# Seven-product Strassen for queries, keys and values in an eight-core attention and gated-FFN kernel

## The diff under test

Values, queries and keys are each made by the seven-product scheme: the seven left operands are the four-quarter sums of the token matrix, now kept in SBUF for all eight pairs (`xsA`, 112 KB of each partition), the right operands are seven sums of the weight's quarters, made high and low on ScalarE and VectorE. Values are then 8 x 7 products of 12 matmuls of 256 columns, queries and keys 8 x 7 products of 12 matmuls of 512 columns. Partial results are added on VectorE between the products of a group. Values and queries are written to DRAM and loaded again for attention. The low parts of the token sums are made by GpSimd, four operations for each pair. The seven early weight units share one load buffer and one sum buffer, where they had two and one; the loads of the output weight `wof` are issued once the last matmul of keys has ended. Cut to its core:

```diff
+    v_d = nc.dram_tensor("v_scr", [NT, 128, 2, DQ], FP16)
+    q_d = nc.dram_tensor("q_scr", [NT, 128, 2, 2, 2, 128], FP16)
...
+    xsA = place("xsA", [128, 8, 2, 7, 4, 128], FP16, at=at(0))
+    kT = (place("kT_hi", [128, KQ, T], FP16, at=at(112)), place("kT_lo", [128, KQ, T], FP16, at=at(128)))
...
+    sfp = place("sfp", [128, 4, 512], F32, at=at(R3 + 24))
+    a21 = place("a21", [128, 512], F32, at=at(R3 + 32))
+    vtmp = [place(f"vtmp{i}", [128, 3, 256], F32, at=at(R3 + 34 + 3 * i)) for i in range(2)]
+    vw = (place("vw_hi", [128, 7, 4, 256], FP16, at=at(R3 + 40)), place("vw_lo", [128, 7, 4, 256], FP16, at=at(R3 + 54)))
+    wqf = [place(f"wqf{i}", [128, KD, 256], F32, at=at(o)) for i, o in enumerate((112, R3 + 14))]
+    wqx = [place(f"wqx{i}", [128, 4, 128], F32, at=at(o)) for i, o in enumerate((120, R3 + 22))]
+    wqs = [(place(f"wqs_hi{i}", [128, 7, 4, 128], FP16, at=at(o)), place(f"wqs_lo{i}", [128, 7, 4, 128], FP16, at=at(o + 7)))
+           for i, o in enumerate((122, R3, R3 + 24))]
+    qst = place("qst", [128, 2, 4, 2, 2, 128], FP16, at=at(R3 + 38))
+    qkt = place("qkt", [128, 3, 512], F32, at=at(R3 + 46))
+    vtk = place("vtk", [128, NT, 2, DQ], FP16, at=at(64))
+    qb = [place(f"qb{i}", [128, 2, 2, 2, 128], FP16, at=at(96 + 2 * i)) for i in range(3)]
...
+    SORD = [1, 5, 2, 6, 7, 3, 4]
...
+    def unit_bufs(u):
+        return (pb[0], tbuf[0]) if u < NEARLY else (pb[1 + u % 2], tbuf[1 + u % 2])
...
+        def xs_spill(z):
+            sy.wait_ge(on["ev_lo_e"], z + 1)
+            sy.wait_ge(on["ev_lo_o"], z + 1)
+            sy.wait_ge(on["sum_lo"], 4 * (z + 1))
+            sy.dma_start(out=xs_d.ap()[z], in_=xsA[:, z ^ 4]).then_inc(on[f"dZ{z % 2}"], 16)
+        def v_spill(z):
+            sy.wait_ge(on["v_l"], z + 1)
             for h in range(2):
...
+                sy.dma_start(out=v_d.ap()[z + 8 * h], in_=vst[z % 2][:, :, h * 512:(h + 1) * 512]).then_inc(on[f"dVs{z % 2}"], 16)
...
+        def q_spill(n):
+            p, g = divmod(n, 2)
+            sy.wait_ge(on["qk_l"], 4 * (n + 1))
+            for h in range(2):
+                dst = q_d.ap()[4 * g + 8 * h:4 * g + 8 * h + 4, :, p].rearrange("z p l a n -> p z (l a n)")
+                sy.dma_start(out=dst, in_=qst[:, h].rearrange("p z l a n -> p z (l a n)")).then_inc(on["dQs"], 16)
+        def q_load(i):
+            if i >= NT:
+                return
+            if i >= 3:
+                sy.wait_ge(on["sc_mm"], groups_to(i - 3))
+            sy.dma_start(out=qb[i % 3], in_=q_d.ap()[i]).then_inc(on[f"dQt{i % 3}"], 16)
...
+        for n in range(NQK):
+            if n < 4:
+                q_spill(n)
+            if n in (0, 2):
+                wq_load(n // 2 + 2)
+            if n == NQK - 1:
+                sy.wait_ge(on["qk_mm"], NPROD * (NQK - 1))
+                for z in range(2):
+                    sy.wait_ge(on[f"dZ{z}"], 16 * NP // 2)
+                    sy.wait_ge(on[f"dVs{z}"], 32 * NP // 2)
+                sy.wait_ge(on["dQs"], 128)
+                for i in range(3):
+                    q_load(i)
+                for h in range(2):
+                    sy.dma_start(out=vtk[:, 8 * h:8 * h + 8],
+                                 in_=v_d.ap()[8 * h:8 * h + 8].rearrange("t p l n -> p t l n")).then_inc(on[f"dVl{h}"], 16)
+            if n < NEARLY:
+                unit_store(n)
...
+        sy.wait_ge(on["qk_mm"], NPROD * NQK)
         for hw in range(KQ):
             sy.dma_start(out=wof[hw], in_=wo_r[:, hw]).then_inc(on["dWo"], 16)
...
     def gpsimd_program(gp):
         for z in range(NP):
...
+            gp.wait_ge(on["sum_hi"], z + 1)
+            for s in range(4):
+                gp.tensor_tensor(xsA[:, z ^ 4, 1, 3 + s].rearrange("p c n -> p (c n)"), sfp[:, s],
+                                 xsA[:, z ^ 4, 0, 3 + s].rearrange("p c n -> p (c n)"), ALU.subtract).then_inc(on["sum_lo"], 1)
         def prep_load(u):
-            if u >= 2:
+            gp.dma_start(out=unit_bufs(u)[0], in_=wprep_d.ap()[u]).then_inc(loaded(u)[0], 16)
+        gp.wait_ge(on["v_mm"], NPROD * NP)
+        for u in range(NEARLY):
+            if u:
+                gp.wait_ge(*stored(u - 1))
+            prep_load(u)
+        gp.wait_ge(on["dZ0"], 16 * NP // 2)
+        gp.wait_ge(on["dZ1"], 16 * NP // 2)
+        gp.wait_ge(on["qk_mm"], NPROD * NQK)
+        for u in range(NEARLY, NUNIT):
+            if u >= NEARLY + 2:
                 gp.wait_ge(*stored(u - 2))
...
             prep_load(u)
...
+        def v_product(z, idx):
+            pr = SORD[idx]
+            b = {1: 0, 2: 0, 5: 2, 3: 2}.get(pr, 1 + 2 * (z % 2))
+            if z == 0:
+                te.wait_ge(on["vw_lo"], idx + 1)
+            if pr == 1:
+                te.wait_ge(on["ev_lo_e"], z + 1)
+                if z:
+                    te.wait_ge(on["v_c11l"], z)
+            elif pr == 5:
+                te.wait_ge(on["sum_lo"], 4 * (z + 1))
+                if z:
+                    te.wait_ge(on["v_c12"], z)
+            elif pr == 2:
+                te.wait_ge(on["v_s1"], z + 1)
+            elif pr == 6 and z >= 2:
+                te.wait_ge(on["v_c21"], z - 1)
+            elif pr == 7:
+                te.wait_ge(on["v_u2"], z + 1)
+            elif pr == 3:
+                te.wait_ge(on["v_s15"], z + 1)
+            elif pr == 4:
+                te.wait_ge(on["ev_lo_o"], z + 1)
+                te.wait_ge(on["v_c22"], z + 1)
+            a = [xsA[:, z ^ 4, hl, LEFT[pr]] for hl in range(2)]
+            w = [vw[hl][:, pr - 1] for hl in range(2)]
+            for kc in range(4):
+                for q, (x_, w_) in enumerate(three([a[0][:, kc], a[1][:, kc]], [w[0][:, kc], w[1][:, kc]])):
+                    ins = mm(bank(b)[:, 0:256], x_, w_, pr in (1, 5, 6) and kc == 0 and q == 0, kc == 3 and q == 2, shared=True)
             ins.then_inc(on["v_mm"], 1)
...
+        def qk_product(n, idx):
+            pr = SORD[idx]
+            p, g = divmod(n, 2)
+            banks = qk_banks(n)
+            b = banks[{1: 0, 2: 0, 6: 1, 7: 1, 4: 1, 5: 2, 3: 2}[pr]]
+            if n == 0 and pr == 1:
+                te.wait_ge(on["ev_lo_o"], NP)
+            if g == 0:
+                te.wait_ge(on["wq_lo"], NPROD * p + idx + 1)
+            if pr == 1 and n == 1:
+                te.wait_ge(on["v_c11l"], NP)
+            elif pr == 5 and n == 1:
+                te.wait_ge(on["v_c12"], NP)
+            elif pr == 1 and n >= 2:
+                te.wait_ge(on["qk_l"], 4 * (n - 2) + 1)
+            elif pr == 5 and n >= 2:
+                te.wait_ge(on["qk_c12"], n - 1)
+            elif pr == 6 and n >= 2:
+                te.wait_ge(on["qk_c21"], n - 1)
+            elif pr == 2:
+                te.wait_ge(on["qk_s1"], n + 1)
+            elif pr == 7:
+                te.wait_ge(on["qk_u2"], n + 1)
+            elif pr == 3:
+                te.wait_ge(on["qk_s15"], n + 1)
+            elif pr == 4:
+                te.wait_ge(on["qk_c22"], n + 1)
+            z0 = 4 - 4 * g
+            a = [xsA[:, z0:z0 + 4, hl, LEFT[pr]] for hl in range(2)]
+            w = [wq_set(p)[hl][:, pr - 1] for hl in range(2)]
+            for kc in range(4):
+                for q, (w_, x_) in enumerate(three([w[0][:, kc], w[1][:, kc]], [a[0][:, :, kc], a[1][:, :, kc]])):
+                    ins = mm(bank(b), w_, x_, pr in (1, 5, 6) and kc == 0 and q == 0, kc == 3 and q == 2, shared=True)
+            ins.then_inc(on["qk_mm"], 1)
...
+        def weight_lo(dst, src, hi, lo, count):
+            ve.wait_ge(on[hi], count)
+            ve.scalar_tensor_tensor(dst[1], src, SA, dst[0], ALU.mult, ALU.subtract).then_inc(on[lo], 1)
+        def weight_part(part, f, x_, dst, w, hi, lo, made, base, xbase):
+            b11, b12, b21, b22 = (quarter(f, o, w) for o in range(4))
+            def to(pr):
+                return [d[:, pr - 1] for d in dst]
+            if part == 0:
+                ve.tensor_tensor(x_, b12, b11, ALU.subtract).then_inc(on[made], 1)
+                weight_lo(to(1), b11, hi, lo, base + 1)
+                weight_lo(to(5), x_, hi, lo, base + 2)
+                ve.wait_ge(on[lo], base + 2)
+            elif part == 1:
+                ve.tensor_tensor(x_, b22, x_, ALU.subtract).then_inc(on[made], 1)
+                ve.tensor_tensor(b12, b22, b12, ALU.subtract).then_inc(on[made], 1)
+                weight_lo(to(2), b21, hi, lo, base + 3)
+                weight_lo(to(6), x_, hi, lo, base + 4)
+                ve.wait_ge(on[lo], base + 4)
+            else:
+                weight_lo(to(7), b12, hi, lo, base + 5)
+                ve.tensor_tensor(x_, b21, x_, ALU.subtract).then_inc(on[made], 1)
+                weight_lo(to(3), b22, hi, lo, base + 6)
+                weight_lo(to(4), x_, hi, lo, base + 7)
...
+        def sums(z):
+            p11, p12, p22 = psC[:, 0:512], psC[:, 512:1024], psB[:, 512:1024]
+            ve.wait_ge(on["ev_a21"], z + 1)
+            if z:
+                ve.wait_ge(on["sum_lo"], 4 * z)
```

(196 more changed lines are left out.)

430 lines of the change are left out of this document (177 added, 253 removed), and 3 rows, old and new, of the table names.

## The program it belongs to

```python
xn = layernorm(x)                                  # x [8, 2048, 1024]
q, k, v = split(einsum('bnd,ed->bne', xn, w_qkv))  # 512 wide each
sim = einsum('bid,bjd->bij', q, k) * 512 ** -0.5   # causal mask
s = einsum('bij,bjd->bid', softmax(sim), v) @ w_out.T + b_out
h = silu(xn @ (w_gate / 127).T) * (xn @ (w_up / 127).T)   # 3072 wide
x = x + s * silu(h @ (w_down / 127).T)
```

## Baseline

| | before |
|---|---|
| median of runs | 1498.57 us |
| profiled execution, its time | 1490.86 us |
| its span (slowest core) | 1489.2 us |
| spans of the eight cores | 1480.2 to 1489.2 us |
| mean granted TensorE clock, by core | 0.983 to 0.991 of full |
| TensorE busy | 1421.3 us, 95% of the span |
| VectorE busy | 725.8 us, 49% |
| ScalarE busy | 333.7 us, 22% |
| GpSimd busy | 91.7 us, 6% |
| chain that ended last | TensorE 89%, DMA 3%, VectorE 3% |

### Profiler output for the unedited kernel

How to read it: one execution, slowest core, us unless ns; L and a number is a source line. 1 busy time by engine, 2 the same in 40 slices (tenths; PEclk the granted TensorE clock), 3 DMA queues, 4 the chain that set the end, 5 groups by cost and what they waited for, 6 DMA issues and landing times.

```text
span 1489.2 us, 26738 instructions; the slowest of 8 cores (1480.2 to 1489.2 us)
## 1 busy us (share of the span) xinstructions
PE 1421.3 (95%) x10515; PEld 969.5 (65%) x10515; DVE 725.8 (49%) x1019; ACT 333.7 (22%) x426; POOL 91.7 (6%) x174
## 2 busy tenths in 40 slices
PE   3889999979989999999999999999999999999997
PEld 2444444436556667788854888844888845888843
DVE  6777233334434443366633557523566623566613
ACT  3644111122111111122210223210223201222200
POOL 0112000000000000000002100002000002000002
PEclk7989999989999999999999999999999999999999
DMA  6543766544699896844477744478644479644444
GB/s 212 179 172 142 156 172 167 158 97 125 189 149 219 218 218 197 310 158 155 144 254 233 241 149 156 142 256 252 227 145 154 145 253 274 206 152 147 156 128 141
DMA packets 116860, 273.53 MB, mean 184 GB/s; under 512 B 41217, under 2 KB 49665, under 8 KB 113410
## 3 DMA queue, kind: packets, MB, share of 16 engines
q1 hardware_dynamic: 100962, 198.41, 43.3%
q0 software_dynamic: 15776, 73.41, 18.5%
HBM read 218.24 MB, written 64.49 MB: 190 GB/s over the span
## 4 chain that ended last, share of the span: by engine, by line
PE 89%; DMA 3%; DVE 3%; issue 2%; ACT 1%; POOL 1%; DVEq 0%; ACTq 0%; POOLq 0%; SPq 0%
PE ps L423 89%; DMA xs_scr<-s_sp 2%; DMA pT_lo<-prow_lo 1%; DVE s_sp L733 1%; PE ps L431 0%; DMA xt<-x 0%; DVE st L690 0%; DVE st L691 0%; DVE wo_lo L843 0%; POOL xs_scr L372 0%; POOL xs_scr L374 0%; ACT xnsc L1031 0%; ACT xnT_hi L1011 0%; DVE stl L835 0%; DVE s_fp L725 0%
## 5 line engine op out<-in xcount | busy, mean ns | idle before, releaser
L423 PE MATMUL ps<-xs,ring 128*128 128x256 f16 x5376 | 587.5, 273 | 0.0
L423 PEld LDWEIGHTS ps<-xs,ring 128*128 128x128 f16 x5376 | 526.1, 98 | 61.7
L423 PE MATMUL ps<-ring,hA_hi 128*128 128x512 f16 x672 | 254.7, 379 | 0.0
L423 PE MATMUL ps<-ring,hA_lo 128*128 128x512 f16 x672 | 254.7, 379 | 0.0
L423 PEld LDWEIGHTS ps<-ring,hA_lo 128*128 128x128 f16 x672 | 65.7, 98 | 79.0
L423 PEld LDWEIGHTS ps<-ring,hA_hi 128*128 128x128 f16 x672 | 65.7, 98 | 78.8
L423 PE MATMUL ps<-pT_hi,v_hi 128*128 128x128 f16 x544 | 93.7, 221 | 13.7 <-DMA pT_lo<-prow_lo 7.4
L423 PE MATMUL ps<-xnT_hi,wqh 128*128 128x512 f16 x256 | 97.0, 379 | 0.0
L423 PE MATMUL ps<-xnT_lo,wqh 128*128 128x512 f16 x256 | 97.0, 379 | 0.0
L423 PE MATMUL ps<-xnT_hi,wql 128*128 128x512 f16 x256 | 97.0, 379 | 0.0
L423 PE MATMUL ps<-pT_lo,v_hi 128*128 128x128 f16 x544 | 93.8, 221 | 0.0
(11 more groups left out here) (134 smaller groups left out, 1525.3 us busy)
## 6 DMA issues: line engine op xcount, KB each, us to landing
ring<-wst_scr SPq DMA_DIRECT2D x252, 512.0 KB, 3.6
pb<-wprep POOLq DMA_DIRECT2D x18, 1024.0 KB, 9.2
wst_scr<-tb SPq DMA_DIRECT2D x72, 256.0 KB, 4.1
xs<-xs_scr POOLq DMA_DIRECT2D x8, 1792.0 KB, 12.1
wst_scr<-pb SPq DMA_DIRECT2D x54, 256.0 KB, 2.8
xt<-x SPq DMA_DIRECT2D x16, 512.0 KB, 5.9
xs_scr<-s_sp POOLq DMA_DIRECT2D x16, 512.0 KB, 4.3
sscr<-stl SPq DMA_DIRECT2D x16, 512.0 KB, 5.8
```

Source lines behind the costliest of these rows:

```text
L423: return te.matmul(out, lhsT, rhs, start=start, stop=stop, skip_group_check=shared)
```

## On the chip

The edit cost 3.9% of the run time.

The changed kernel is slower: 1554.22 us (median of four runs, 1549.18 to 1559.88), and the ratio to the kernel before is 1.0389, 95% interval 1.034 to 1.0439. On another chip, as a control beside the experiments, the ratio was 1.0345 (1.0282 to 1.0407). Ratios leave out executions in which the cores of a die ran at a clearly lower granted clock and took some per cent longer, as the one of 1721.03 us of the kernel before. The profiled execution took 1551.52 us, its span is 1549.9 us on core 4; the spans of the eight cores run from 1532.3 to 1549.9 us.

The account below looks back on a forecast made before the run. TensorE was taken to bound queries and keys, but not the first stage. Queries and keys 6, first stage 0 and attention's start 6 made about 12 us more than some 1495 us: 1507 us, range 1479 to 1533 us.

Parts of the forecast that it names:

- Start of attention, given 6 us: Attention's start: output weight's loads, 4.9 us each, begin at the end of the keys' matmuls, softmax 1 behind them; 6 us more.
- First stage, forecast to come out even: Values stage, 147.6 us, not bound by TensorE: smaller matmuls and less spill against added VectorE work; change put at 0.
- The sum of work: First stage: value matmuls fall from 83 to 73 us, mostly hidden; VectorE gains value weights, some 13 us, and query weights, 7.5 us.
- the alternation between TensorE and VectorE inside a pair: First stage: a ping-pong inside each pair, counted within a stage expected to come out even.
- the prediction's own strongest way to slower: Ping-pong costs 3 us in each of eight pairs, late sums 2 us per query/key group: about 1545 us; over 2% slower: 0.15.
- Queries and keys, forecast at 172 us: Second stage, bound by TensorE: matmuls fall to 145.2 us, waits and delays added; about 172 us, 6 us more.
- The waits between products 6 and 7: Queries and keys: product 7 waits until VectorE has read product 6 from the same bank; about 1.1 us, eight times, 9 us.
- The delays by clumped weight sums and the single unit buffer: Queries and keys, behind groups 0, 2, 4: eleven sums, a weight unit and the single load buffer; 18 us.
- The rest, forecast unchanged: FFN and rest of attention: no term of their own in the sum 6 + 0 + 6.
- the expected gain: Matmuls removed: 20.6 us in queries and keys; values from 83 to 73 us, mostly hidden. All waits hidden: about 1470 us.

## Looking back

### Why the prediction was wrong

**The outcome and its main cause.** The prediction was 1507 us, no change, with a range of 1479 to 1533 us; measured were 1554.22 us and a ratio of 1.0389. Almost half of the loss, 29.2 of 60.7 us, lies in one place, the start of attention, between the first score matmul and the first output projection. There TensorE waits 34.4 us, where it waited 6.4, for a softmax that stands on ScalarE behind the output weight, and the output weight comes late because the 4 MB of values that went to DRAM come back just ahead of it, in the same queue. Loading the output weight earlier, and nothing else, took that wait away and brought the stretch from 42 to 46 us to 16 to 26 us, with a ratio of 1.0231; but there the stage ahead ran at a lower granted clock and covered part of the loads. With the other two causes undone as well the stretch took 31 to 33 us. Those two were each undone alone: two ScalarE steps swapped in the first stage took it from 164 to 167 us to 150 to 156, ratio 1.0218; the weight sums of the second stage spread out took its 14.4 us of waits away, ratio 1.0237. The three ratios come from a chip on which the changed kernel was not run, so they do not say how much each is worth in the whole. With all three the kernel stood at 0.9944 of the kernel before, beside 1.0345 for the changed kernel on the same chip.

**Start of attention, given 6 us, cost 29.2: the step that failed.** The mechanism was named in part (the output weight's loads start at the end of the keys and softmax 1 stands behind them on ScalarE; in fact the transposed softmax of tile 0 does, too), but it was priced with the 4.9 us to landing that the trace before shows for such a load. That figure belongs to loads issued some 18 us ahead of the end of the keys, in a stretch with free DMA engines (share 0.36 in the last 23 us). After the change 4 MB of values stand ahead in the queue: issuing the four loads took 19.5 us, landing 23.9 us each in the median. With half of the values issued behind them ScalarE's wait fell only from 28.3 to 19.5 us. And the bytes themselves were never counted: with the output weight early and the waits of the stages ahead repaired, TensorE waits 22.3 us for the values, and with the second half of the values issued behind the output weight and the last early weight unit, 10.0 MB still move in 41.4 us at a DMA share of 0.98 to 1.02, where the kernel before moves 5.2 MB, and the stretch takes 29 to 34 us. With 4 MB of them held back (2 MB of values, 2 MB of FFN weight units) it took 17.4 to 19.6 us, and attention behind it 17 us more in the mean of the cores, so that the kernel stayed at 0.999. The reload of values and queries beside the weight units is thus a cost that the three repairs leave: 31 to 33 us against 15 to 16, some 16 us, and no order of the loads that was tried brought the stretch below 28.9 us. Section "Issuing engines are not separate DMA queues" of the Trainium skill's page "DMA: Bandwidth & Descriptors" says that transfers of all issuing engines share the same 16 DMA engines; by that, GpSimd's loads should suffer from SyncE's values, and the trace agrees: a weight unit landed after 14.4 us, where it took 8.7.

**First stage, forecast to come out even, cost 18.5 us: the second step that failed.** The sum of work was about right: the value matmuls need some 10 us less at full clock, and VectorE was busy 108.7 us against 105.1. But TensorE was busy 108.57 us against 109.31, at a granted clock of 0.87 where it had been 0.91, and so the 10 us did not come; the prediction had no term for the clock. And its idle time rose by 19 us. What the prediction named but took as covered was the alternation between TensorE and VectorE inside a pair. Product 7 waited 3.2 us on average in each of the eight pairs, 25.4 us in all, because the partial sum stood on VectorE behind a low part, that behind a high part on ScalarE, and that behind 2.36 us of layer norm. Swapping the two ScalarE steps cut the waits to 12.6 us and the stage from 166.1 to about 151 us, some 6 us of it idle time and 9 us busy time at the higher granted clock of 0.95. The 3 us per pair were the prediction's own strongest way to slower, which it priced rightly and held to be unlikely; the order of both programs stood in the kernel and could have been followed. GpSimd's low parts, 4.5 us a pair, are named by none of TensorE's waits, and the kernel with the swap is 15 us faster in this stage with them in place. One operation took 1.155 us where VectorE's of that size take 0.69, a ratio of 1.7. Section "Elementwise — side-by-side cycle accounting" of the page "GPSIMD Engine Reference" of the Trainium skill gives 1.96 for a larger size, 2048 elements; direction and order agree.

**Queries and keys, forecast at 172 us, took 175.6: close, but not in all its parts.** The matmuls fell as forecast, to 145.2 us of TensorE. The waits between products 6 and 7 were put at 9 us and measured 8.2. The delays by clumped weight sums and the single unit buffer were put at 18 us; measured were 14.4 us of waits in three groups, plus 7.8 us of matmuls at a lower granted clock, which was no term of the prediction; that the sum is so close is in part luck. With the sums spread the 14.4 us vanished and the stage took 160.3 us with the single buffer still in place, so the sums were the cause and the buffer was not.

**The rest, forecast unchanged.** The FFN took 885.9 us in both. The rest of attention took 5.0 us more on the slowest core; over the cores it is 262.9 to 276.8 us after and 262.9 to 271.8 us before, and what differs is one wait for a softmax row that a DMA transposes, 12.3 us at tile 6 (counted from 0) in the changed kernel against 7.4 us at tile 8 in the kernel before. Its cause was not tried.

**Where the expected gain went.** The scheme took about 30 us of matmuls away, but 17 of these came back as slower matmuls: TensorE was busy only 13.7 us less. And its waits, most of them brought in by the change, made it idle 74.4 us more. With the three repairs the ratio is 0.994, no change at the 2% level; what is left there is the wait of 22.3 us for the values and the waits between products.

### What to carry to other kernels

A transfer's time to landing in a trace holds for the traffic of that moment. When a change moves data through DRAM, add up the megabytes of the stretch where they come back, and look which small, urgent loads stand behind them in the same queue. When products are fewer but depend on sums between them, follow each sum back through the other engines' programs to the first thing that it really stands behind; here a swap of two independent steps gave 15 us in a stage in which the scheme saves 10 us of matmuls.

### What was not expected of the hardware

- SyncE's issue of a load is not of fixed length: four loads of 512 KB took 2.5 us to issue ahead of the values and 19.5 us behind 4 MB of them, but under 2 us behind 2 MB; seven stores of 256 KB behind 6 MB took 27.6 us. So SyncE's own program stops, too, and later loads are not even issued.
- Waits went with a slower clock. In the second stage 22.6 us of idle time came with 7.8 us of slower matmuls; in the 8 us behind one of the 4.8 us waits the mean granted clock was 0.80, and 0.55 over the 45 us start of attention, where the lower of the two levels, 1.2 GHz, is 0.50.
- On one chip the granted clock stood at 0.81 for most of the second stage on many cores, in several of the kernels, while the FFN of nearly all of them ran at 1.00; there that stage took 189 to 202 us instead of 175. Windows of such cores are shown above only for the start of attention with the output weight early.
